# Attention and feed-forward block on one core: the first sequence set up by TensorE and ScalarE, its first feed-forward burst moved from behind pair 2 to behind pair 0

**Trace summary.** The page is one execution under the profiler, slowest core; times in us unless marked ns, Lnnn a source line. Parts: engine busy times, 40 slices in busy tenths (PEclk is TensorE's granted clock), DMA queues, the critical chain, the costliest instruction groups (busy, mean ns, idle before and its releaser), DMA issues.

```text
span 885.1 us, 16246 instructions
## 1 busy us (share of the span) xinstructions
PE 841.3 (95%) x6272; PEld 429.9 (49%) x6272; DVE 665.9 (75%) x1352; ACT 689.6 (78%) x741; POOL 255.5 (29%) x520
## 2 busy tenths in 40 slices
PE   1579999999999999999999999999999999999997
PEld 1144554546445464544645464454645446454453
DVE  7589599767988679785997769986797957973252
ACT  1547878887888878888788887888788787888874
POOL 1222324232341314323151323413144231422311
PEclk9989999999999999999999999999999999999999
DMA  8927517393474907556173843749166571722202
GB/s 215 284 73 136 141 72 167 108 164 111 141 163 101 189 28 191 156 96 179 71 168 108 153 123 111 162 111 167 72 177 169 81 194 47 164 41 49 60 1 37
DMA packets 187309, 110.23 MB, mean 125 GB/s; under 512 B 139040, under 2 KB 155488, under 8 KB 186208
## 3 DMA queue, kind: packets, MB, share of 16 engines
q1 hardware_dynamic: 177248, 106.52, 50.0%
q10 hardware_dynamic: 9984, 2.66, 1.5%
HBM read 75.53 MB, written 33.62 MB: 123 GB/s over the span
## 4 chain that ended last, share of the span: by engine, by line
PE 90%; DVE 5%; DMA 3%; SPq 1%; ACT 1%; issue 0%; DVEq 0%
PE o_ps L505 29%; PE work L536 22%; PE work L520 20%; PE scores L485 18%; DMA xt_w<-w2t 2%; PE work L550 1%; ACT probs L415 1%; DVE g_lo L641 1%; DVE stats L597 1%; DMA q_dram<-xt_pair 1%; DVE xt_w L688 0%; DVE xn L616 0%; SPq L285 0%; DMA xn<-x 0%; DVE g_hi L640 0%
## 5 line engine op out<-in xcount | busy, mean ns | idle before, releaser
L415 ACT ACTIVATE probs<-scores 128x1024 f32<-128x1024 f32 x576 | 558.1, 1023 | 111.2 <-PE scores L485 111.0
L407 POOL TENSOR_SCALAR_AFFINE_SELECT probs<-probs 128x256 f32<-128x256 f32 x512 | 253.0, 514 | 618.1 <-ACT probs L415 613.4
L505 PE MATMUL o_ps<-probs,v_ones 128*32 128x512 f32 (+3 forms) x3072 | 279.7, 493 | 1.6 <-DVE o_sb L708 1.6
L485 PE MATMUL scores<-q_stack,k_stack 64*128 64x512 f16 (+3 forms) x1536 | 186.9, 331 | 16.1 <-DMA k_stack<-k_dram 10.9
L505 PEld LDWEIGHTS o_ps<-probs,v_ones 128*32 128x32 f32 x3072 | 83.7, 109 | 130.6 <-issue 115.0
L485 PEld LDWEIGHTS scores<-q_stack,k_stack 64*128 64x128 f16 x1536 | 52.8, 94 | 176.2 <-ACT probs L415 108.0
L536 PE MATMUL work<-g_hi,w_hi 128*128 128x512 f32 x256 | 112.8, 440 | 0.0
L520 PE MATMUL work<-xt_hi,w_hi 128*128 128x512 f32 x256 | 104.2, 407 | 5.5 <-DVE gelu L732 5.5
L536 PE MATMUL work<-g_hi,w_lo 128*128 128x512 f32 x256 | 102.6, 401 | 0.0
L536 PE MATMUL work<-g_lo,w_hi 128*128 128x512 f32 x256 | 101.2, 395 | 0.0
L520 PE MATMUL work<-xt_lo,w_hi 128*128 128x512 f32 x256 | 100.5, 392 | 0.0
(11 more groups left out here) (46 smaller groups left out, 626.7 us busy)
## 6 DMA issues: line engine op xcount, KB each, us to landing
q_stack<-q_dram SPq DMA_DIRECT2D x63, 256.0 KB, 3.9
k_stack<-k_dram SPq DMA_DIRECT2D x126, 128.0 KB, 4.0
q_dram<-xt_pair SPq DMA_DIRECT2D x31, 512.0 KB, 4.8
w<-w1t SPq DMA_DIRECT2D x8, 1024.0 KB, 7.8
k_dram<-xt_pair SPq DMA_DIRECT2D x16, 512.0 KB, 3.4
even<-even_dram SPq DMA_DIRECT2D x8, 1024.0 KB, 4.7
xt_w<-w2t SPq DMA_DIRECT2D x8, 1024.0 KB, 6.2
out<-acc SPq DMA_DIRECT2D x128, 64.0 KB, 2.7
```

Of the source, the lines that this page charges most:

```text
L407: pool.affine_select(out=blk, in_=blk, compare_op=ALU.is_ge, fill=0.0, base=0, pattern=[[0, 2], [1, P]], channel_multiplier=-1).then_inc(m ...
L415: act.activation(probs[:, slot % RING, 2 * half:2 * half + 2, :].rearrange("p h q -> p (h q)"), scores[:, half, :], ACT.Exp, scale=EXP_SCA ...
L485: last = pe.matmul(scores[:, half, h * BANK + at:h * BANK + at + n], k_stack[rows, g % 2, half, kb * P:(kb + 1) * P], q_stack[rows, g % 2, ...
L505: last = pe.matmul(o_ps[VW * j:VW * (j + 1), half, q0 % BANK:q0 % BANK + n], v_ones[:, kb, heads_of(g).start + 2 * j, :], probs[:, slot % ...
```

**Old kernel.**

| | us |
|---|---|
| median of 3 executions | 887.17 (887.03 to 887.37) |
| profiled execution | 886.85 |
| its span, first to last instruction | 885.1 |
| busy in the span: TensorE | 841.3 (95%) |
| ScalarE | 689.6 (78%) |
| VectorE | 665.9 (75%) |
| chain that ended last: TensorE's share | 90% |

**Computes.**

```python
x = L0_attn_x                                # (8, 1024, 256), fp32
xn = _layernorm(x, axis=-1)
# attention: q = k = v = xn split into 16 heads of 16
w = einsum('bhqd,bhkd->bhqk', q, k) / sqrt(16);  causal;  softmax;  out = einsum('bhqk,bhkd->bhqd', w, v)
# ffn:
lt = x[:, 1:17]; even = lt[:, ::2]; odd = lt[:, 1::2]
m1 = (even[:, :4, :, None] * odd[:, :4, None, :]).reshape(B, 1024, 256)
m2 = (even[:, 4:, :, None] * odd[:, 4:, None, :]).reshape(B, 256, 1024)
h = gelu(x @ W1.T + scale * einsum('bsd,bhd->bsh', x, m1) + b1)
out = h @ W2.T + scale * einsum('bsh,boh->bso', h, m2) + b2
x + attention(xn) + ffn(xn)
```

**Patch.**

- The 8 even rows of the first sequence are no longer stored and loaded. TensorE multiplies a column of the identity, broadcast, by `xn` (8 matmuls of 128x256 into the scores banks); ScalarE copies them to `even` in two halves (`copy_even`).
- The four uses of the first transposes go to four banks (`work` and `o_ps`, `first_bank`). ScalarE makes the high parts and the copies to `xt`; VectorE only the low parts.
- ScalarE's copies of the values come after these. The first sequence's `acc` is loaded by SP behind the stacks of group 1, no longer by ACT at the start.
- SP loads W2 ahead of the second half of the pair stores and of the stacks of group 1.
- The first burst stands behind pair 0; ffn2's first tile follows from pair 1, and pairs 6 to 9 have 3 passes each where they had 6. Both halves of W2 are so split ahead of and behind that burst; `add_b2` comes in pair 1 as before, which is now behind the burst.

```diff
-FIRST_BETWEEN = {**BETWEEN, 2: [], 3: [("ffn2", 0, 0, 0, 6)]}
+FIRST_BETWEEN = {**BETWEEN, 1: [("ffn2", 0, 0, 0, 6)], 2: []}
...
-    0: [],
-    1: [],
-    2: [("ffn1", 0, 0, MT)],
-    3: [("ffn2", 0, 0, 6, 12)],
-    4: [("ffn2", 0, 0, 12, 18)],
-    5: [("ffn2", 0, 0, 18, 24)],
-    6: [("ffn2", 0, 1, 0, 6), ("xn", 0)],
-    7: [("ffn2", 0, 1, 6, 12), ("xn", 1)],
-    8: [("ffn2", 0, 1, 12, 18), ("xn", 2)],
-    9: [("ffn2", 0, 1, 18, 24), ("xn", 3)],
+    0: [("ffn1", 0, 0, MT)],
+    1: [("ffn2", 0, 0, 6, 12)],
+    2: [("ffn2", 0, 0, 12, 18)],
+    3: [("ffn2", 0, 0, 18, 24)],
+    4: [("ffn2", 0, 1, 0, 6)],
+    5: [("ffn2", 0, 1, 6, 12)],
+    6: [("ffn2", 0, 1, 12, 15), ("xn", 0)],
+    7: [("ffn2", 0, 1, 15, 18), ("xn", 1)],
+    8: [("ffn2", 0, 1, 18, 21), ("xn", 2)],
+    9: [("ffn2", 0, 1, 21, 24), ("xn", 3)],
...
-    return (1, 10) if b else (2, 10)
+    return (1, 10) if b else (0, 10)
...
+        first_bank = [work[:, 0, :], work[:, 1, :], o_ps[:, 0, :], o_ps[:, 1, :]]
...
-            sp.wait_ge(xn_half_ready, 1)
-            store_even(0)
             store_k(0, 0)
             q_part(sp, 0, 0, 0)
             sp.wait_ge(pair_out[0], 16 * STORE_DMAS)
             stacks_half(sp, 0, 0, 0)
-            load_even(0)
+            sp.wait_ge(xt_split, 1)
+            load_w2()
             store_heads(0, 1)
             load_stacks(0, 1)
-            sp.wait_ge(xt_split, 1)
-            load_w2()
+            load_acc(0)
...
+            def copy_even(half):
+                act.wait_ge(first_rows, half + 1)
+                act.copy(even[:, NLORA * half:NLORA * (half + 1), :].rearrange("p i d -> p (i d)"), scores[:, half, :])\
+                   .then_inc(first_even, 1)
...
-                acc_quarter(act, 0, j)
-            act.wait_ge(xn_ready, 1)
-            act.wait_ge(v_ones_made, 1)
-            copy_v(0)
+            for u in range(XT_USES):
+                act.wait_ge(first_t, u + 1)
+                act.activation(xt_pair[:, 0, u // 2, BANK * (u % 2):BANK * (u % 2 + 1)], first_bank[u], ACT.Copy,
+                               scale=QSCALE).then_inc(first_hi, 1)
             act.wait_ge(pair_ready, 1)
             q_part(act, 0, 0, 1)
-            copy_v(1)
+            for u in range(XT_USES):
+                act.wait_ge(first_lo, u + 1)
+                act.copy(xt[:, u // 2, BANK * (u % 2):BANK * (u % 2 + 1)], first_bank[u]).then_inc(first_xt, 1)
+            copy_even(0)
             act.wait_ge(pair_out[0], 16 * STORE_DMAS)
             stacks_half(act, 0, 0, 1)
-            copy_v(2)
-            copy_v(3)
+            copy_even(1)
+            act.wait_ge(v_ones_made, 1)
+            for g in range(GROUPS):
+                copy_v(g)
...
             for u in range(XT_USES):
-                transpose_xn(0, u)
+                pe.wait_ge(xn_half_ready if u == 0 else xn_ready, 1)
+                for t in range(BANK // P):
+                    last = pe.transpose(first_bank[u][:, P * t:P * (t + 1)],
+                                        xn[:, 4 * (u % 2) + t, P * (u // 2):P * (u // 2 + 1)], ident[:, :])
+                last.then_inc(first_t, 1)
+            for i in range(2 * NLORA):
+                row = 2 * i + 1
+                last = pe.matmul(scores[:, i // NLORA, D * (i % NLORA):D * (i % NLORA + 1)],
+                                 ident[:, row:row + 1].broadcast_to([P, P]), xn[:, 0, :], start=i % 2 == 0, stop=True,
+                                 skip_group_check=True)
+                if i % NLORA == NLORA - 1:
+                    last.then_inc(first_rows, 1)
+            pe.wait_ge(first_even, 2)
             scores_of(0)
...
+                    if slot == 0:
+                        pe.wait_ge(first_xt, XT_USES)
...
-                dve.wait_ge(even_in, 16 * b + 16)
+                if b:
+                    dve.wait_ge(even_in, 16 * b)
+                else:
+                    dve.wait_ge(first_even, 1)
...
                     if b == 0 and p == 0:
                         add_m2(0)
+                        split_m2(0)
...
-                    if p == SPLIT_M2[1] and b or (b, p) == (0, 1):
-                        split_m2(1 if b else 0)
+                    if p == SPLIT_M2[1] and b:
+                        split_m2(1)
```

More of the change, by code:

```diff
@@ L154, in _uses @@
 def _uses():
-    pieces = [("xn", 0, u) for u in range(XT_USES)]
+    pieces = []
     for b in range(B):
@@ L168, in _uses @@
         what, b, *key = piece
-        at = sum(key) % 2 if what == "ffn1" else key[1] if what == "ffn2" else key[0] % 2 if b == 0 else 0
+        at = sum(key) % 2 if what == "ffn1" else key[1] if what == "ffn2" else 0
         bank[piece] = at, had[at]
@@ L176 @@
 USE = _uses()
-assert len(USE) == XT_USES * B + B * (2 * MT + 2 * DT)
+assert len(USE) == XT_USES * (B - 1) + B * (2 * MT + 2 * DT)
 STACK_DMAS = 2 + GH
@@ L246, in attention_ffn @@
         x_in = [sem(f"x_in{i}") for i in range(4)]
-        acc_in, w1_in, w2_in = sem("acc_in"), sem("w1_in"), sem("w2_in")
+        acc_in = [sem("acc_in0"), sem("acc_in1")]
+        w1_in, w2_in = sem("w1_in"), sem("w2_in")
         stacks_in = [sem("stacks_in0"), sem("stacks_in1")]
@@ L250, in attention_ffn @@
         xn_half_ready = sem("xn_half_ready")
+        first_t, first_hi, first_lo, first_xt = sem("first_t"), sem("first_hi"), sem("first_lo"), sem("first_xt")
+        first_rows, first_even = sem("first_rows"), sem("first_even")
         pair_out = [sem(f"pair_out{t}") for t in range(DT)]
@@ L270, in acc_quarter @@
             eng.dma_start(acc[VW * j:VW * (j + 1), b % 2, :, :, :],
-                          x[b, :, :].rearrange("(a r) (t j c) -> j r t a c", r=VW, t=DT, j=QUARTERS)[j]).then_inc(acc_in, 16)
+                          x[b, :, :].rearrange("(a r) (t j c) -> j r t a c", r=VW, t=DT, j=QUARTERS)[j]).then_inc(acc_in[b % 2], 16)
         def q_part(eng, b, t, part):
@@ L316, in load_even @@
             def load_even(b):
-                sp.wait_ge(even_out, 16 * b + 16)
+                sp.wait_ge(even_out, 16 * b)
                 sp.dma_start(even[:, :, :], even_dram[b, :, :].partition_broadcast(P)).then_inc(even_in, 16)
@@ L543, in transpose_xn @@
             def transpose_xn(b, u):
[L544 to L547, removed]
+                pe.wait_ge(xn_ready, b + 1)
                 bank = bank_for("xn", b, u)
@@ L681, in add_m2 @@
                 dve.wait_ge(w2_in, 16 * b + 16)
+                if b == 0:
+                    dve.wait_ge(first_even, 2)
                 step = HID // D
@@ L699, in add_b2 @@
             def add_b2(b, t):
-                dve.wait_ge(acc_in, 16 * QUARTERS * (b + 1))
+                dve.wait_ge(acc_in[b % 2], 16 * QUARTERS * (b // 2 + 1))
                 part = acc[:, b % 2, t, :, :]
@@ L746, in _ @@
             ln_apply(1, xn_ready)
[L747 to L756, removed]
+            for u in range(XT_USES):
+                tok = slice(BANK * (u % 2), BANK * (u % 2 + 1))
+                dve.wait_ge(first_hi, u + 1)
+                ins = dve.scalar_tensor_tensor(xt_pair[:, 1, u // 2, tok], first_bank[u], QSCALE,
+                                               xt_pair[:, 0, u // 2, tok], ALU.mult, ALU.subtract)
+                ins.then_inc(first_lo, 1)
+                if u % 2:
+                    dve.wait_ge(first_lo, u + 1)
+                    dve.sem_inc(pair_ready, 1)
             dve.wait_ge(consts_in, 16 * (1 + QUARTERS))
-            for u in range(XT_USES):
-                evacuated("xn", 0, u)
+            dve.wait_ge(first_xt, XT_USES)
             scale_odd()
```

**Predicted.** TensorE, busy nearly the whole span, bounds the kernel, so only its early waits could go: second burst at 96.45 against 106.71, 10.3 us less, giving 876.9 us. Forecast range 874.5 to 879.5 (70%); wider range 874.0 to 882.5.

**Effect.** Run time went down by 1.3%.

The changed kernel takes 876.21 us (median of 4, 875.17 to 876.42) against 887.12 for the kernel before (median of 4): a ratio of 0.9874, 95% interval 0.9859 to 0.9890. That is 10.9 us less; 876.9 was forecast. The profiled execution took 876.32, its span is 874.5. TensorE has 96% of it instead of 95%.

What follows compares the result with a forecast made beforehand.

Steps and rivals of the forecast that it cites:

- first scores: Start of TensorE's first scores, after the last stack load: 29.0 us, middle of 28.1 to 30.0, against 29.45 before.
- W1 ready: VectorE's product and split of W1, 8.0 us from 24.65, end at 32.7, without the 5.29 us even-rows wait.
- W2's first half split: VectorE's W2 product from 32.7 takes 4.94 us; half a split then ends at 39.7, before the first tile's 40.0.
- wait for slot 8's evacuation: TensorE's wait for VectorE to empty o_ps behind the first burst: 0 to 1.6 us, taken as 0.3.
- second burst: Start of the first sequence's second ffn burst: 96.45 us against 106.71, 10.3 less; work from there on unchanged.
- the even rows hidden: The 8 even-row matmuls (0.6 to 7.3 us) and ScalarE's copies finish before the first scores, costed at nothing.
- W2 landing at about 32: W2's load, issued by SP at 24.65, takes 7.0 us like the even rows' load before it.
- the burst without a stop: First burst: VectorE ready by 0.3 us, so the 5.51 us wait goes; 48 passes take 11.6 us, ending at 50.2.
- ScalarE's round as the floor of the light pairs: Pairs 2 to 9 take at least 4.61 us each, 36.9 together; four light pairs lose 1.7 us to ScalarE.
- no wait for W2 over 1 us: Expected profile sign: VectorE waits no more than 1 us for W2, against 4.81 us before.
- W2 late: Rival: W2 lands at 38.0, its split ends at 44.9, the burst waits; 5.6 us lost, 882.5; 14%.
- a clock that stays low: Rival: TensorE stays at 1.2 GHz through the first burst, 7.1 us more, and pairs 1 and 2; 888; 4%.

Runs made afterwards that it cites:

- balanced: The changed kernel with ffn2's pieces spread more evenly over pairs 1 to 9 of the first sequence: 875.11 us, and 874.95 on a second timing.
- w2_late: The changed kernel with W2 loaded behind the second-half pair stores and the stacks of group 1, as in the kernel before: 885.34 us.
- the tables alone: The kernel before with the new ffn tables (burst behind pair 0, W2's first half split right behind its product) and the old setup: 888.77 us.
- the setup with the old tables: The changed kernel with the old ffn tables, burst behind pair 2 again: 884.63 us.
- even_dram: The changed kernel with the even rows stored and read back through DRAM again, ahead of W2's load: 884.54 us.
- setup_acc_early: The changed kernel with the old ffn tables (burst behind pair 2) and acc loaded on ScalarE's queue at the start: 880.24 us.

**Why the prediction was right.**

**The sum.** What was forecast, and what the profile has:

| | before | forecast | after |
|---|---|---|---|
| first scores | 29.45 | 29.0 | 28.94 |
| W1 ready | 39.38 | 32.7 | 30.40 |
| W2's product starts | 44.19 | 32.7 | 32.34 |
| W2's first half split | 55.90 | 39.7 | 39.34 |
| burst starts | 48.01 | 38.6 | 38.2 |
| burst ends | 66.66 | 50.2 | 49.56 |
| wait for slot 8's evacuation | 1.6 | 0.3 | 0.51 |
| second burst | 106.71 | 96.45 | 96.27 |

The four steps that carry it held: the even rows hidden, W2 landing at about 32 like the load that stood there before, the burst without a stop, and ScalarE's round as the floor of the light pairs. The last shows in the chain above: from pair 7 on it goes through ScalarE in each pair, 77.66 to 82.27, 4.61 us. The even rows' matmuls, sized at 0.6 to 7.3 us, took 4.28 and were over at 20.22. Burst to burst it took 46.7 us; the sum had 45.95 + 0.3.

**Where it was luck.** The 29.0 for the first scores was the middle of a range. The profile has 28.94, but `balanced`, whose start is the same, had 29.19 and 28.54 in its two. W2's landing near 32 is two errors that cancel: it was issued at 23.75, not 24.65, and took 8.6 us, not the 7.0 of the even rows.

**Sizes that were off.** W1 was ready 2.3 us sooner than forecast. ScalarE takes a 128x512 tile out of PSUM in 0.60 us, not the 0.69 of the earlier trace rows, and its four high parts were done at 16.8; its q store was issued at 16.19, not 17.0. `scale_odd` started at 19.00, not 20.4. And W1's product took 3.25 us at 23.15, not the 4.01 of the earlier trace rows. None of it reached the sum, since W2's landing was then the later one: VectorE waited 1.93 us for it. The forecast had W2 landed at 32 and W1 ready at 32.7, so W1 set the start of W2's product; in the run the landing did, and one of the forecast's signs (no wait for W2 over 1 us) failed. That the product started at 32.34 all the same, near the 32.7, is luck too. The margin at the first copy was 0.5 us, not 0.3.

**The rivals.** W2 late was the one to fear: `w2_late` cost 8.0 us by its profile where the rival had 5.6, with W2 landed at 39.68 instead of 38.0. The rival's reason, 13.34 us for a load behind 2.5 MB, isn't what that run showed: there the load took 7.8, and it was late because it was issued late. It didn't happen on its own because SP reached the load at 23.75. The slower one, a clock that stays low, didn't come: it was back at 37.75, before the burst. It came back right behind pair 0's values, during the scores of slot 3 (37.59 to 38.22), and not because of the burst; in the kernel before it came back at 39.34, also behind those values and well ahead of the burst.

**What the forecast did not see.** It gave the reason for the gain as a sum of waits that go, and said nothing of what each half of the change is worth. They depend on one another more than that sum shows: the tables alone lose 1.7 us, the setup with the old tables gains 2.5, or 6.4 with `acc` loaded early, and both gain 10.9. One dependency was not in the prediction at all, the late `acc`: `load_acc(0)` behind the stacks was costed at nothing without naming its cover. Its cover is the burst.

**What to carry to other kernels.**

When a burst of one engine is moved earlier, list everything that its partner engine has ahead of its part in program order, and each item's load; the burst is as early as the last of these, and a partial setup can make the early burst slower than the late one. A load may be put late only with the name of the work that hides it beside it, because that cover goes when someone moves the work. And where a second engine sets the round of each step, a step with little work costs that round anyway, so fill the steps up to the round.

**What the runs showed of the hardware.**

**TensorE's clock at the start.** By the trace's record of the granted clock it was at full from 17.27 to 24.10 in the changed kernel, while TensorE ran the transposes and the 8 matmuls of the even rows (12.12 to 20.22) and then stood idle, at half until 37.75, then full. In the kernel before and in `even_dram`, with the transposes alone, no rise stands ahead of 39.34 and 38.79. The return moves from execution to execution and the second burst with it: 37.75 and 96.27, 38.98 and 96.80 for the changed kernel, whose first scores start at 28.94 both times; 37.61 and 95.71, 35.90 and 94.84 for `balanced`, where 0.65 of the 0.87 us is also in the first scores (29.19 and 28.54). That is a scatter of up to 1 us that no table explains, and any difference below it needs more runs than were made.

**GpSimd and VectorE are slower side by side.** In `setup_acc_early` four masks ran while VectorE added `b2` (start us, us):

```profile
39.46 3.48 POOL L410 TENSOR_SCALAR_AFFINE_SELECT probs<-probs 128x256 f32<-128x256 f32 x4 [3.53 <-ACT probs L418]
39.54 2.77 DVE L732 TENSOR_TENSOR acc<-acc,b_sb 128x1024 f32<-128x1024 f32 x2
...
42.72 0.64 PE L519 MATMUL o_ps<-probs,v_ones 128*32 128x256 f32 x8 [0.98 <-POOL probs L410]
```

A mask takes 0.42 us by itself (the median there); two of these four took 1.39, about as long as the addition beside each (1.43 and 1.31), and TensorE waited 0.98 for the second. The other way round, W1's product took 3.25 us at 23.15 with no mask running and 4.01 and 4.17 at 31 with masks beside it. The Trainium skill says of these two engines (SBUF — State Buffer, Who interferes with whom) that they share a pair of ports under an exclusive lock; the trace agrees. That W1's product went faster for this reason is the likely reading of its three durations, not one that a run isolated.

**Issuing can be the slow part of a small-packet load.** SP needed 12.67 us to issue the four parts of `acc` (256 KB each, rows of 128 bytes) behind the stacks, and 6.16 for the next four at 65.49. The four loads of the next x, of the same size in rows of 1 KB, took 3.10 at 43.80, but 7.54 at 31.85 in the kernel before, so the stage counts too. On ScalarE's queue at the start each part was issued in 0.59 to 0.71, but the load behind the first part then took 4.97 and those behind the next two 1.2 each; in the changed kernel, with no part among them, these four loads of 8 KB took 2.00 together. In the changed kernel nothing behind the parts on SP could start: the next x was issued at 43.80 instead of 31.85. Here that was hidden, since x is first read in pair 2, at 59.83.
